# The token dispatch of a 16-expert layer rebuilt: one-hot rows in eights on two engines, shares on GpSimd, the final residual as a matrix product

### What does this kernel compute?

```python
gp = jax.nn.softmax(xf @ Wr + br, axis=-1)             # 4 groups
order = jnp.argsort(-gp, axis=-1)
sp_k = jnp.take_along_axis(gp, order, axis=-1)[:, :KG]  # KG = 2
act = jnp.cumsum(sp_k, axis=-1) <= GTP                  # GTP = 0.9
act = act.at[:, 0].set(True)
mp = sp_k * act
rn = mp / (jnp.sum(mp, axis=-1, keepdims=True) + 1e-09)
...
ep = jax.nn.softmax(jnp.einsum('nd,gde->nge', xf, Wgate) + bgate, axis=-1)
...
return (w_group[:, :, None] * w_exp * SCALE).reshape(N, E)
...
for e in range(E):
    h = jax.nn.silu(xf @ W1[e]) * (xf @ W3[e])
    out = out + tw[:, e:e + 1] * (h @ W2[e])
...
h = h + _L0_ffn_ref(_layernorm(h, axis=-1), ...)
```

### What does the change do?

The order of the choices is found from the logits ahead of their exponential, and the largest probability isn't normalized; the share arithmetic goes from VectorE to GpSimd. One-hot rows are written eight in one instruction on VectorE, and 16 of the first 24 by ScalarE as relu(1 - |slot - s|). Expert starts and empty-slot numbers are folded into matrix products and prepared constants. The count of the first half is issued ahead of two turns. Warm-up products stand both ahead of and behind the lists. Experts 8 to 10 are loaded later. At the end TensorE adds the residual through the identity, and VectorE's separate sum goes. Cut to its core:

```diff
 NG8 = 8
-WARM = 12
+WARM_LISTS, WARM = 10, 8
+ROW_BATCH, ACT_ROWS = 8, 16
...
-FREE_LATE = 11
+FREE_SOON = 8
...
-            load_experts(FREE_EARLY, FREE_LATE)
+            load_experts(FREE_EARLY, FREE_SOON)
             store_shares(0)
...
-            load_experts(FREE_LATE, E)
+            load_experts(FREE_SOON, E)
...
+            pool.tensor_tensor(choice_adds[:, :, :], kd[0:RT, KD_K:KD_K + K * TB].unsqueeze(2).to_broadcast([RT, K * TB, E]),
+                               kd[0:RT, KD_LANE:KD_LANE + E].unsqueeze(1).to_broadcast([RT, K * TB, E]), ALU.subtract).then_inc(s["masks_set"], 1)
...
-                pool.tensor_tensor(slot_first[:, at, 0:E], code,
-                                   kd[0:RT, KD_TOK + b * n:KD_TOK + (b + 1) * n].unsqueeze(2).to_broadcast([RT, n, E]), ALU.mult)\
+                pool.wait_ge(s["adds_ready"], b + 1)
+                pool.tensor_tensor(slot_first[:, at, 0:E], code, row_adds[:, b, :].unsqueeze(2).to_broadcast([RT, n, E]), ALU.mult)\
                     .then_inc(s["tok_ready"], 1)
                 pool.wait_ge(s["tok_ready"], b + 1)
-                pool.tensor_tensor(code, code,
-                                   kd[0:RT, KD_K + b * n:KD_K + (b + 1) * n].unsqueeze(2).to_broadcast([RT, n, E]), ALU.mult)\
+                pool.tensor_tensor(code, code, choice_adds[:, :, :], ALU.mult)\
                     .then_inc(s["first_ready"], 1)
+            def spread_shares(b):
+                gs = slice(b * NG // B, (b + 1) * NG // B)
+                ts = slice(b * TB, (b + 1) * TB)
+                S3 = [RT, NG // B, 4]
+                pool.wait_ge(s["mask_ready"], b + 1)
+                pool.tensor_tensor(top2[:, gs, :], top2[:, gs, :], keep2[:, gs].unsqueeze(2).to_broadcast(S3), ALU.mult)\
+                    .then_inc(s["share_step"], 1)
+                pool.wait_ge(s["share_step"], 4 * b + 1)
+                pool.tensor_tensor(rn[:, gs, :], chosen[:, 0, gs, :], top2[:, gs, :], ALU.add).then_inc(s["share_step"], 1)
+                pool.wait_ge(s["share_step"], 4 * b + 2)
+                pool.wait_ge(s["share_ready"], b + 1)
+                pool.tensor_tensor(rn[:, gs, :], rn[:, gs, :], p1[:, gs].unsqueeze(2).to_broadcast(S3), ALU.mult).then_inc(s["share_step"], 1)
+                pool.wait_ge(s["share_step"], 4 * b + 3)
+                of = rn[:, gs, :].rearrange("p (t a) e -> p t a e", t=TB)
+                pool.tensor_scalar(of[:, :, 0, :], of[:, :, 0, :], float(G) ** -0.5, None, ALU.mult).then_inc(s["share_step"], 1)
+                pool.wait_ge(s["share_step"], 4 * b + 4)
+                pool.tensor_tensor(tw[:, ts, :].rearrange("p t (g e) -> p t g e", g=G), of[:, :, 1:, :],
+                                   of[:, :, 0, :].unsqueeze(3).to_broadcast([RT, TB, G, EPG]), ALU.mult).then_inc(s["tw_ready"], 1)
+            spread_shares(0)
             spread_first(0)
+            spread_shares(1)
             spread_first(1)
...
             act.activation(std1[:, 0:1], eps[:, :], ACT.Silu)
+            act.wait_ge(s["masks_set"], 7)
+            act.wait_ge(s["difT_done"], NT)
+            act.wait_ge(s["slot_ready"], 1)
+            for n in range(ACT_ROWS // ROW_BATCH):
+                for i in range(n * ROW_BATCH, (n + 1) * ROW_BATCH):
+                    last = act.activation(slot_rows[:, i, :], slot_at[:, :], ACT.Abs, bias=slot_of[:, i:i + 1], scale=-1.0)
+                last.then_inc(s["far_ready"], 1)
+                act.wait_ge(s["far_ready"], n + 1)
+                rows = slot_rows[:, n * ROW_BATCH:(n + 1) * ROW_BATCH, :]
+                act.activation(rows, rows, ACT.Relu, bias=one_col[:, 0:1], scale=-1.0).then_inc(s["rows_act"], 1)
...
+                    mm(o[:, 0:TB * E], one_row[:, :], kd[0:1, KD_E:KD_E + E].unsqueeze(1).to_broadcast([1, TB, E]),
+                       start=True, stop=False, skip_group_check=True)
+                    mm(o[:, 0:TB * E], before[:, :], mask[:, 0:TB, :], start=False, stop=False, skip_group_check=True)
...
+                mm(o[:, 0:TB * E], one_row[:, :], kd[0:1, KD_E:KD_E + E].unsqueeze(1).to_broadcast([1, TB, E]),
+                   start=False, stop=False, skip_group_check=True)
...
+                pe.wait_ge(s["first_ready"], b + 1)
                 for i in range(b * K * TB, (b + 1) * K * TB):
-                    pe.wait_ge(s["rows_ready"], i + 1)
-                    if i % (K * TB) == 0:
-                        pe.wait_ge(s["first_ready"], b + 1)
+                    if i % ROW_BATCH == 0:
+                        if i < ACT_ROWS:
+                            pe.wait_ge(s["rows_act"], i // ROW_BATCH + 1)
+                        else:
+                            pe.wait_ge(s["rows_ready"], (i - ACT_ROWS) // ROW_BATCH + 1)
                     last = mm(ps[:, 7, 0:2 * E], slot_rows[:, i, :], slot_first[:, i, :], start=i == 0, stop=i == NT * K - 1)
...
+            pe.wait_ge(s["difT_saved"], NT)
+            pe.wait_ge(s["kd_in"], 16)
+            pe.wait_ge(s["masks_set"], 7)
+            count_places(0)
             turn_back(5)
             logits(4)
             logits(5)
...
             count_places(1)
             pe.wait_ge(s["xh_saved"], NT // 2)
+            pe.wait_ge(s["ident_set"], 1)
+            for i in range(WARM_LISTS):
+                mm(ps[:, 0, 0:SL], ident, ident, start=True, stop=True)
             first_lists(0)
             first_lists(1).then_inc(s["list_done"], 1)
-            pe.wait_ge(s["ident_set"], 1)
             for i in range(WARM):
                 mm(ps[:, 0, 0:SL], ident, ident, start=True, stop=True)
...
             pe.wait_ge(s["places_set"], KEPT)
-            for i, places in enumerate((place_first, place_last)):
...
+            def add_up(i, places, w):
+                of, at = divmod(w, NWIN)
+                at = of * CB + at * FPW * V
+                mm(ps[0:WROWS, w // 2, (w % 2) * D:(w % 2 + 1) * D], places[:, at:at + WROWS], yg[:, (NB - KEPT + i) % 4, :],
+                   start=i == 0, stop=False, skip_group_check=True)
+            pe.wait_ge(s["yg_ready"], NB - 1)
+            for w in range(NW - 2):
+                add_up(0, place_first, w)
+            pe.wait_ge(s["yg_ready"], NB)
+            for w in range(NW - 2, NW):
+                add_up(0, place_first, w)
+            pe.wait_ge(s["yr_in"], 16 * B)
+            for w in range(NW):
+                add_up(1, place_last, w)
+                last = mm(ps[0:WROWS, w // 2, (w % 2) * D:(w % 2 + 1) * D], ident[0:WROWS, 0:WROWS], yr[:, w, :],
+                          start=False, stop=True, skip_group_check=True)
+                if w % 2:
+                    last.then_inc(s["kept_done"], 1)
             pe.wait_ge(s["oh_done"], OHC)
...
-            def route_compare(b):
+            def route_order(b):
...
-                dve.wait_ge(s["lexp2_done"], b + 1)
-                link(dve.tensor_reduce(lsum[:, gs], pr[:, gs, :], X, ALU.add))
-                link(dve.reciprocal(lsum[:, gs], lsum[:, gs]))
-                link(dve.tensor_tensor(pr[:, gs, :], pr[:, gs, :], lsum[:, gs].unsqueeze(2).to_broadcast(S3), ALU.mult))
+                dve.wait_ge(s["lexp2_ready"], b + 1)
                 for w, off in wins:
-                    last = dve.tensor_tensor(w[:, gs, off:4], pr[:, gs, 0:4 - off], pr[:, gs, off:4], ALU.is_ge)
+                    last = dve.tensor_tensor(w[:, gs, off:4], lg[:, gs, 0:4 - off], lg[:, gs, off:4], ALU.is_ge)
                 link(last)
...
-            def route_rank(b):
...
-                dve.scalar_tensor_tensor(out=top1[:, gs, :], in0=rank[:, gs, :], scalar=0.0, in1=pr[:, gs, :],
-                                         op0=ALU.is_equal, op1=ALU.mult)
+            def route_second(b):
+                gs = slice(b * NG // B, (b + 1) * NG // B)
+                dve.wait_ge(s["lexp2_done"], b + 1)
+                dve.tensor_reduce(lsum[:, gs], pr[:, gs, :], X, ALU.add)
                 link(dve.scalar_tensor_tensor(out=top2[:, gs, :], in0=rank[:, gs, :], scalar=1.0, in1=pr[:, gs, :],
                                               op0=ALU.is_equal, op1=ALU.mult))
-                dve.tensor_reduce(p1[:, gs], top1[:, gs, :], X, ALU.add)
                 link(dve.tensor_reduce(p2[:, gs], top2[:, gs, :], X, ALU.add))
-            def route_second(b):
+                dve.tensor_scalar(chosen[:, 0, gs, :], rank[:, gs, :], 0.0, None, ALU.is_equal)
+                link(dve.tensor_scalar(p1[:, gs], p2[:, gs], 1.0, None, ALU.add))
+                link(dve.scalar_tensor_tensor(out=keep2[:, gs], in0=lsum[:, gs], scalar=0.9, in1=p1[:, gs],
+                                              op0=ALU.mult, op1=ALU.is_ge))
+            def route_shares(b):
                 gs = slice(b * NG // B, (b + 1) * NG // B)
-                link(dve.tensor_tensor(keep2[:, gs], p1[:, gs], p2[:, gs], ALU.add))
-                link(dve.tensor_scalar(keep2[:, gs], keep2[:, gs], 0.9, None, ALU.is_le))
                 link(dve.tensor_tensor(p2[:, gs], p2[:, gs], keep2[:, gs], ALU.mult))
```

(114 more changed lines are left out.)

11 lines of the change are left out of this document (removed).

### What did one profiled run look like?

The page is one execution under the profiler, slowest core; times in us unless marked ns, Lnnn a source line. Parts: engine busy times, 40 slices in busy tenths (PEclk is TensorE's granted clock), DMA queues, the critical chain, the costliest instruction groups (busy, mean ns, idle before and its releaser), DMA issues.

```text
span 273.8 us, 5969 instructions
## 1 busy us (share of the span) xinstructions
PE 238.7 (87%) x2008; PEld 226.6 (83%) x2008; DVE 169.4 (62%) x527; ACT 129.9 (47%) x258; POOL 130.2 (48%) x174
## 2 busy tenths in 40 slices
PE   6989989999863043989999999999999999999784
PEld 5789667999753032889999999999999999999784
DVE  5505699999898999838534433446454544544592
ACT  5804785787733000032223256675766666663033
POOL 2020700376661022568877757777776767542000
PEclk9966999999985555699999999999999999999979
DMA  6999000941106990197115111121211142100968
GB/s 165 390 299 295 25 0 4 376 201 42 42 18 177 390 321 10 32 377 284 44 56 153 56 54 42 53 54 52 54 50 54 52 131 61 41 26 25 266 203 243
DMA packets 19157, 35.72 MB, mean 130 GB/s; under 512 B 3718, under 2 KB 11831, under 8 KB 18904
## 3 DMA queue, kind: packets, MB, share of 16 engines
q1 hardware_dynamic: 16048, 28.76, 31.9%
q0 software_dynamic: 3008, 6.56, 8.2%
q10 hardware_dynamic: 72, 0.02, 0.0%
HBM read 26.67 MB, written 8.66 MB: 129 GB/s over the span
## 4 chain that ended last, share of the span: by engine, by line
PE 71%; DVE 16%; DMA 4%; issue 2%; ACT 2%; POOL 1%; SPq 1%; DVEq 0%; ACTq 0%
PE ps L1024 16%; PE ps L1009 15%; PE ps L1003 15%; PE ps L902 4%; PE ps L1074 3%; DVE region_a L1330 3%; DMA xg<-x2tab_dram,idx 2%; DMA wvx<-in_wvx_dram 2%; PE ps L781 2%; PE ps L801 2%; PE ps L1059 2%; PE ps L989 2%; PE ps L923 2%; PE ps L869 1%; PE ps L870 1%
## 5 line engine op out<-in xcount | busy, mean ns | idle before, releaser
L1442 DVE TENSOR_TENSOR hT<-sil,ps 128x512 f32<-128x512 f32 x48 | 33.0, 688 | 64.8 <-ACT sil L726 47.4
L569 POOL DMA_INDIRECT yk_dram<-yg,to x46 | 48.8, 1062 | 28.7 <-DVE yg L1457 25.4
L563 POOL DMA_INDIRECT xg<-x2tab_dram,idx x48 | 48.2, 1005 | 18.7 <-issue 14.3
L1024 PE MATMUL ps<-wall,hT 128*128 (+1 forms) x384 | 51.1, 276 | 0.0
L1024 PEld LDWEIGHTS ps<-wall,hT 128*128 128x128 f32 x384 | 46.7, 192 | 0.2 <-issue 0.2
L719 ACT ACTIVATE xTb<-ps 128x128 f32<-128x128 f32 x48 | 13.3, 278 | 66.1 <-PE ps L989 66.0
L733 ACT ACTIVATE w_up<-wall 128x1024 f32 x32 | 33.8, 1057 | 12.9 <-issue 12.9
L1009 PE MATMUL ps<-xTb,w_up 128*128 128x128 f32 x256 | 33.8, 275 | 0.0
L1003 PE MATMUL ps<-xTb,w_up 128*128 128x128 f32 x256 | 33.8, 275 | 0.0
L726 ACT ACTIVATE sil<-ps 128x512 f32<-128x512 f32 x48 | 28.1, 585 | 10.7 <-PE ps L1003 10.7
L1009 PEld LDWEIGHTS ps<-xTb,w_up 128*128 128x128 f32 x256 | 31.2, 192 | 0.0
(11 more groups left out here) (225 smaller groups left out, 410.2 us busy)
## 6 DMA issues: line engine op xcount, KB each, us to landing
wall<-in_wexp_dram SPq DMA_DIRECT2D x16, 768.0 KB, 8.5
region_b<-yk_dram SPq DMA_DIRECT2D x6, 448.0 KB, 4.5
yk_dram<-blank SPq DMA_DIRECT2D x8, 280.0 KB
out_dram<-wall SPq DMA_DIRECT2D x8, 256.0 KB, 2.7
ids_wide<-in_ids_dram SPq DMA_DIRECT2D x1, 1792.0 KB, 11.5
wvx<-in_wvx_dram SPq DMA_DIRECT2D x2, 516.0 KB, 6.9
wo<-in_wo_dram SPq DMA_DIRECT2D x2, 512.0 KB, 5.8
region_b<-in_pick_dram SPq DMA_DIRECT2D x1, 896.0 KB, 6.8
```

The lines of the kernel that those rows point to most:

```text
L563: pool.indirect_dma_start(xg[:, b % NG8, :], None, x2tab, bass.IndirectOffsetOnAxis(idx[:, b:b + 1], 0))\
L569: pool.indirect_dma_start(yk_dram, bass.IndirectOffsetOnAxis(to[:, b:b + 1], 0), yg[:, b % 4, :], None)\
L1024: last = mm(ps[:, 4 + b % 2, 0:D], hT[:, b % 2, c * SL:(c + 1) * SL], w[:, c * D:(c + 1) * D], start=c == 0, stop=c == HC - 1)
L1442: dve.tensor_tensor(hT[:, b % 2, :], sil[:, b % 2, :], ps[:, 2 + b % 2, :], ALU.mult).then_inc(s["gate_done"], 1)
```

### How fast was the old version?

| what | value |
|---|---|
| median of 3 runs (lowest to highest) | 275.92 us (274.52 to 276.58) |
| the profiled execution: time, span | 275.94 us, 273.8 us |
| busy: PE, DVE, ACT, POOL | 238.7, 169.4, 129.9, 130.2 us |
| chain that ended last, by engine | PE 71%, DVE 16%, DMA 4% |
| ACT copy 128x128 (L719) | 278 ns each |
| PE matmuls, three lines of the experts (L1003, L1009, L1024) | 275 to 276 ns each |

### What was predicted before the run?

From about 75 to 111 us the kernel was taken to wait for the dispatch, a nearly unbroken VectorE chain, with the rest following at TensorE's pace. 275.9 - 9.3 (dispatch) - 1.5 (end) + 1.4 (gathers) gave about 266.5 us, range 262 to 271.

### Did it help?

New time over old: 0.9671, so faster.

The changed kernel takes 266.89 us (median; 265.96 to 267.5), the kernel before 276.23 us over the runs beside it: a ratio of 0.9671, 95% interval 0.962 to 0.9722. In the profiled executions the span went from 273.8 to 265.4 us; the changed kernel's profiled execution was the longest of its four (267.5 us).

A forecast was written before the change was run, and what follows sets the result against it.

The forecast's parts named there:

- The one-hot rows: Dispatch on VectorE: 48 single rows of 10.4 us become four wide instructions of 4.6 us, 16 rows on ScalarE; saves 5.8 us.
- The estimate by size from the 1,536-element compare: Dispatch on VectorE: that compare takes 1.74 us, so a 1,024-element row instruction should cost about 1.16 us.
- The small arithmetic: Dispatch: normalization, shares and place sum take some ten small instructions of each half off VectorE; 2 us per half, 4 us.
- The lists in a burst: Dispatch: TensorE must work off its lists in a burst, warm-up ahead of them, which gives back about 0.5 us.
- The charge for the gathers: First gathers: eight experts, not five, load as they run; 1 to 1.5 us charged for longer TensorE waits.
- the risk that was charged: First batches: gathers come late under weight traffic, TensorE idles and its clock falls; 279 us; slower by over 1%: chance 0.04.
- The end: Kernel's end: VectorE's 2.52 us sum goes, TensorE gets 12 more products before the 9.05 us expansion; some 1.5 us stay.
- the charge of 1.4 us: Amount added in the forecast sum for longer waits at the first gathers, from a range of 1 to 1.5 us.

### Why was the prediction right, and where its terms were off?

The prediction said 266.5 us, the measured median is 266.89 us. The main cause is the one it named: the dispatch, a chain on VectorE that everything behind it waits for, became shorter, from 35.41 to 26.96 us between the first addition of the router's biases and the reading of the first list. The experts behind it, up to TensorE's first product for the last two batches, took the same time (142.38 and 142.59 us), so this gain came through to the end. Undone one at a time, writing the rows in eights with ScalarE's help is worth 3.07 us of it, the shares on GpSimd 2.26 us, and the ranking from logits without normalization 2.18 us, each measured in one profile; 0.9 us was not isolated.

**The one-hot rows: mis-sized.** The prediction took 10.4 us of single rows against 4.6 us of wide instructions, a gain of 5.8 us. Written one by one again, they lengthened the dispatch by 3.07 us; the row instructions of VectorE by themselves went from 10.4 us before to 6.0 us (1.16 and 4.83), 4.4 us less. Two things were missed, and both are GpSimd's work beside VectorE's. The three wide instructions of the second half took 4.83 us, not 3.5 us: GpSimd's two products of 0.83 and 0.90 us were served between them, and their records stretched to 1.69 and 1.76 us. With VectorE held back until GpSimd had finished, each wide instruction took 1.16 us again and the products their 0.83 and 0.90 us. And the single rows were themselves slow before for that reason in part: four were written in a microsecond beside GpSimd's products and eight without them, so 24 of them took 5.21 us there, and 4.23 us in the run with single rows, where GpSimd had only some short share instructions to do. By this reading these 0.98 us come from the earlier start of the first half's slots, not from the writing in eights; no run undoes that start alone. The estimate by size from the 1,536-element compare was right for the instruction (1.157 us measured, 1.16 us estimated); what was wrong was to take both engines' times as if each were alone. The Trainium skill, page "SBUF — State Buffer", section "SBUF: two separate sides", says that VectorE with two SBUF inputs and a GpSimd instruction that reads SBUF take one shared port pair as a lock held for a whole instruction. The stretched and the separate durations agree with that, but for 0.4 us: served strictly one after another the five instructions would have taken 5.2 us, not 4.83 us.

**The small arithmetic: right, a little low.** Ten small instructions of each half off VectorE (normalization, shares, place sum) were put at 4 us; putting back the shares and the ranking from normalized probabilities measured 2.26 + 2.18 = 4.4 us, without the place sum (0.25 us of each half before).

**The lists in a burst: not paid.** Some 0.5 us, for which the prediction gave no row, were to be given back, since TensorE makes its last list products at the end instead of as the rows come. It did wait 2.85 us for GpSimd, but then made 16 products in 0.57 us and, when the last rows were there, 8 in 0.39 us, and the list was read 0.50 us behind the last row, as against 0.52 us before the change.

**The charge for the gathers: not borne out in size.** 1 to 1.5 us were charged because eight experts, not five, are loaded beside the first gathers. (Before the change it was the fourth gather that TensorE waited for, not the third, as the prediction had it.) The experts' piece grew by only 0.2 us. The loads begin when the second gather has landed, with eight (107.92 us) as with five (106.18 us), about when GpSimd issues the fourth gather (107.89 and 106.06 us). In the changed kernel's profile TensorE had the half clock from 103 to 112 us (0.50), after waits in the lists and ahead of the first gather, so it came to the fourth batch too late to wait. With three experts loaded earlier it had the full clock from 108 us (1.00) and waited 0.74 us there; with eight loads and the full clock, in the run with the old end, it waited 0.98 us, and the experts took 141.63 us as against 141.50 us. The time with five loads, 265.89 us, lies within the noise of 266.89 us. Once, with the shares back on VectorE, the wait for that gather was 2.55 us and the clock fell behind it; that profile's experts took 144.83 us. So the risk that was charged is there, but of six profiled executions with eight loads it lengthened the experts in one.

**The end: right in direction, its limit misread.** 1.5 us were expected because VectorE's 2.52 us go and TensorE gets 12 products. The profile shows 1.4 us, but the mean over six executions with the new end is 16.16 us, about 1 us below the 16.95 and 17.48 us of the old one. What limits the new end is the load of the parts (the experts' results that were stored and come back to be added in pairs), which no term of the sum had: the first pair sum starts 4.79 to 5.82 us behind TensorE's first product for the last two batches, when that load lands, and 6.1 us behind it with VectorE's sum in front, in both executions.

So in the profiled executions the dispatch gave 8.45 us where 9.3 us were forecast, and it began 1.03 us later; the charge of 1.4 us, of which 0.2 us was paid, made up for a part of it. The medians are 9.3 us apart, the two profiled executions 8.4 us. The total was right partly because errors of 1 to 3 us in the terms cancelled.

### What carries over to other kernels?

When one engine's serial chain holds up all others, count what stands in it and price each piece by its own row, but price VectorE's work beside GpSimd's products as one sum: five such instructions took 4.83 us together here, where their times alone add up to 5.2 us. Moving short instructions to an idle engine paid nearly in full (2.26 us for ten instructions, 2.5 to 2.8 us expected). And an instruction that is removed from in front of a wait for a load gains only the time by which it outlasted the load.

### What did the runs show of the hardware?

Not expected: VectorE's instruction that writes one 88x128 row of 16 bits from one tensor is slowed by GpSimd's two-input products too. In the kernel before eight were written in a microsecond without them and four beside them, in both halves; in the run with single rows most took 241 ns and the longest, beside the products, 899 ns. The record of an instruction includes the time for which the other engine holds it up: GpSimd's product shows 1.69 us beside VectorE's wide instruction and 0.83 us alone, so a long duration in such a pair is a sign of the other engine. ScalarE took 2.43 us for |slot - s| of eight such rows, one by one, and 1.15 us for the second pass over their 1,024 elements at once, as fast as VectorE's wide compare (1.16 us).
